# Block 3 of a four-block model: fusion with five batches under way, two convolutions moved, chunk products parted

**Profile.** One profiled execution on the slowest core, in us unless ns is written; L12 is line 12 of the kernel. 1 busy time (PEld: TensorE's weight loads), 2 busy tenths in 40 slices (PEclk: granted clock), 3 DMA queues, 4 the chain that ended last, 5 costly groups with the idle time before them and its releaser, 6 DMA issues. The chain is left out here.

```text
span 2889.2 us, 44054 instructions
## 1 busy us (share of the span) xinstructions
PE 2125.6 (74%) x15996; PEld 1090.1 (38%) x15996; DVE 1844.0 (64%) x2951; ACT 1167.1 (40%) x2397; POOL 426.7 (15%) x575
## 2 busy tenths in 40 slices
PE   4476778732538768888868766997778797678798
PEld 3011113421328612222235211886533344555454
DVE  6688887656844387878624588332555495856565
ACT  3699994310002136666643322233433101135433
POOL 3000000000551122222210341113500000000100
PEclk9788889855769969999977777998989799867799
DMA  8512110000345512222100000221112312200000
GB/s 289 103 23 44 22 22 1 14 9 0 105 142 154 147 31 39 51 48 39 27 13 0 21 31 9 98 91 41 42 53 75 102 70 71 67 4 1 22 1 30
DMA packets 146759, 155.28 MB, mean 54 GB/s; under 512 B 53136, under 2 KB 122338, under 8 KB 146586
## 3 DMA queue, kind: packets, MB, share of 16 engines
q1 hardware_dynamic: 131936, 119.71, 16.1%
q0 software_dynamic: 12928, 25.47, 3.6%
q10 hardware_dynamic: 1728, 7.87, 0.7%
HBM read 87.29 MB, written 68.55 MB: 54 GB/s over the span
## 5 line engine op out<-in xcount | busy, mean ns | idle before, releaser
L786 DVE TENSOR_REDUCE a_nmax<-a_first 128x2 f32<-128x1024 f32 x256 | 307.3, 1219 | 87.7 <-PE a_first L883 71.2
L381 ACT ACTIVATE a_E<-a_scores,a_nmax 128x512 f32<-128x512 f32 x512 | 343.3, 726 | 21.7 <-DVE a_nmax L340 21.4
L864 ACT ACTIVATE a_E<-a_scores 128x512 f32<-128x512 f32 x512 | 278.2, 597 | 159.3 <-PE a_scores L897 141.8
L340 DVE TENSOR_REDUCE a_nmax<-a_scores 128x2 f32<-128x1024 f32 x256 | 300.3, 1217 | 37.0 <-PE a_scores L398 35.5
L398 PE MATMUL a_scores<-a_Vh,a_Kh 48*128 48x512 bf16 x512 | 113.7, 461 | 132.4 <-ACT a_E L381 101.4
L897 PE MATMUL a_scores<-a_Qh,a_Kh 51*128 51x512 bf16 x512 | 143.1, 398 | 51.5 <-ACT a_E L864 39.1
L409 PE MATMUL a_out<-a_E,a_QS 128*32 128x512 f32 x1024 | 165.9, 727 | 2.7 <-DVE a_QS L350 2.6
L883 PE MATMUL a_first<-a_Kh,a_Qh 48*128 48x512 bf16 x512 | 122.2, 419 | 34.6 <-DVE a_nmax L786 23.9
L1885 PE MATMUL a_ps_q<-a_yT,a_selI 32*128 32x512 f32 x128 | 101.7, 885 | 57.5 <-DVE a_state L1943 34.1
L910 PE MATMUL a_out<-a_E,a_V 128*32 128x512 f32 x1024 | 143.0, 632 | 0.4 <-POOL a_V L720 0.2
L398 PEld LDWEIGHTS a_scores<-a_Vh,a_Kh 48*128 48x128 bf16 x512 | 24.8, 96 | 304.2 <-ACT a_E L381 218.3
(11 more groups left out here) (464 smaller groups left out, 4644.4 us busy)
## 6 DMA issues: line engine op xcount, KB each, us to landing
f_up<-in_L_up SPq DMA_DIRECT2D x32, 256.0 KB, 2.9
slots<-zeros ACTq DMA_DIRECT2D x12, 640.0 KB, 15.4
a_rows_k<-a_parts SPq DMA_DIRECT2D x16, 384.0 KB
a_Kh<-a_rows_k SPq DMA_DIRECT2D x16, 384.0 KB, 5.8
a_Vh<-a_rows_v SPq DMA_DIRECT2D x16, 384.0 KB, 9.4
a_Qh<-a_rows_q SPq DMA_DIRECT2D x32, 192.0 KB, 4.6
a_Kh<-a_rows_k SPq DMA_DIRECT2D x32, 192.0 KB, 5.1
f_xe<-slots SPq DMA_DIRECT2D x40, 128.0 KB, 2.0
```

The costliest lines, as they stand in the source:

```text
L340: v.tensor_reduce(nmax[:, rd % 2, r1, :, q], ps_s[u % 3][:], AX.X, ALU.max, negate=True).then_inc(S["max_ready"], 1)
L381: m = a.activation(E[:, u % NE, x], ps_s[u % 3][:, x], ACT.Exp, bias=nmax[:, rd % 2, r1, x, q:q + 1], accum_out=Z[:, rd % 2, r1, x, q:q + 1])
L786: v.tensor_reduce(out, ps_f[u % 2][:], AX.X, ALU.max, negate=True).then_inc(S["max_ready"], 1)
L864: a.activation(E[:, u % NE, x], ps_s[x][:], ACT.Exp, scale=SCALE).then_inc(S["exp_ready"], 1)
```

**Timings so far.**

| | us |
|---|---|
| time, median of 3 | 2881.85 |
| the profiled execution | 2890.78 |
| its span in the profile | 2889.2 |
| TensorE busy in the span | 2125.6 |
| VectorE busy | 1844.0 |
| ScalarE busy | 1167.1 |
| GpSimd busy | 426.7 |

**Computes.**

```python
q, k, v = silu(conv4(h @ Wq)), silu(conv4(h @ Wk)), silu(conv4(h @ Wv))
beta = sigmoid(h @ Wb)
# delta rule in chunks of 32: q, k normalised, v and k scaled by beta
attn = inverse(I + strict_lower(kb @ k.T))          # by 31 steps of substitution
u, w = attn @ v, attn @ kb
for chunk in chunks:                                # scan over the state S
    a_loc = lower(q @ k.T); u = u - w @ S
    o = q @ S + a_loc @ u;  S = S + k.T @ u
ms = multiscale_conv(v, taps 3, 15, 31) @ kernel_mix_w @ channel_mixer_w
gate = concat(h, mean|ms|, mean|o|, mean|v|)        # means by head
wts = softmax(gelu(gate @ fusion_w1 + b1) @ fusion_w2 + b2)   # 3 per head
out = wts0 * ms + wts1 * o + wts2 * v
out = out * rsqrt(mean(out * out) + 1e-5) * o_norm_w
x = x + out @ Wo
```

**Patch.** In `chunk_inputs3` the sums of squares of q and k go to two blocks of 32 rows instead of being added into 8 rows, and their inverse roots are spread from two blocks of 32 rows; the chunk products `quads` are parted in two halves with semaphores of their own. In the solve stage TensorE convolves six batches instead of eight, and ScalarE instead of VectorE makes the transposed copies of the inverse. The last two batches' convolutions go, two taps at a time, between the products of `chunk_scan3`; `eye` is loaded a stage earlier, and the loads of q are issued ahead by ScalarE with a semaphore for each batch. `fusion3` has a new order with six steps of different batches in each turn, three buffers for the branches and `o`; the features are padded to 32 columns and held twice, the three weighting products are one instruction, and the division by the softmax sum is folded into the normalisation. The rest of the diff moves buffers.

```diff
@@ chunk_inputs3
-                        m = pe.matmul(ps_b[0:8, :], hm8[:, n], sq[:, n], start=(n == 0), stop=(n == 1))
+                        m = pe.matmul(ps_b[32 * n:32 * n + 32, :], hm[:], sq[:, n], start=True, stop=True)
...
-                        m = pe.matmul(ps_n[:, n], sp8[:, n], rs[:], start=True, stop=True)
+                        rows = slice(32 * n, 32 * n + 32)
+                        m = pe.matmul(ps_n[:, n], sp8[rows], rs[rows], start=True, stop=True)
...
                     proj(b, 2)
                     if b:
-                        quads(b - 1)
+                        quads_a(b - 1)
                     sums(b)
                     if b + 1 < NB:
                         proj(b + 1, 0)
+                    if b:
+                        quads_l(b - 1)
+                    if b + 1 < NB:
                         proj(b + 1, 1)
                     spread(b)
@@ solve_and_convolve3
-                v.memset(M[:].rearrange("p t c e -> p t (c e)")[:, :, 0:CH * CH:CH + 1], 1.0)
-                v.drain()
-                for t in range(NG):
-                    v.tensor_copy(MT[:, t], M[:, t].rearrange("p c e -> p e c")).then_inc(S["solved"], 1)
+                v.memset(M[:].rearrange("p t c e -> p t (c e)")[:, :, 0:CH * CH:CH + 1], 1.0).then_inc(S["inverted"], 1)
...
-                for b in range(NB):
+                for b in range(CONV3):                    # CONV3 = 6
...
+                    if b == CONV3 - 2:
+                        a.wait_ge(S["inverted"], 1)
+                        for t in range(NG):
+                            a.copy(MT[:, t], M[:, t].rearrange("p c e -> p e c")).then_inc(S["solved"], 1)
@@ chunk_scan3
+                    def taps_of(i):
+                        b, j = CONV3 + i // 8, i % 8
+                        if j == 0 and b > CONV3:
+                            pe.wait_ge(S["ms_read"], b - CONV3)
+                        for s in range(2 * j, min(2 * j + 2, MIXED3)):
+                            m = pe.matmul(ps_m[:], G[:, s], VT[:, b, PAD3 - s:PAD3 - s + T], start=(s == 0),
+                                          stop=(s == MIXED3 - 1))
+                        if j == 7:
+                            m.then_inc(S["ms_done"], 1)
...
                             solve(i + 1)
+                        taps_of(i)
                         step_matrices(i)
...
+                    for b in range(NB):
+                        a.dma_start(AQ[:, b, 1].rearrange("p n c -> p (n c)"), spill["q"][b]).then_inc(q_loaded[b], 16)
...
-                            v.wait_ge(S["q_loaded"], NB * 16 if b >= NB - RING3 else (b + RING3) * 16)
+                            v.wait_ge(q_loaded[b], 16)
@@ fusion3
+        def turns(i):
+            return [b if 0 <= b < NB else None for b in (i + 2, i + 1, i, i - 1, i - 2, i - 3)]
...
+            @block.tensor                                 # order in a turn, each step where its batch exists
+                for i in range(-2, NB + 2):
+                    b_in, b_hid, b_sum, b_norm, b_out, b_add = turns(i)
+                    turn(b_in, 0); turn(b_in, 1); turn_features(b_hid); logits(b_sum)
+                    turn(b_in, 2); turn_out(b_out); hidden(b_hid); project(b_out)
+            @block.scalar
+                    branch(b_in, 0); branch(b_in, 1); features(b_hid); roots(b_norm); exponentials(b_sum)
+                    branch(b_in, 2); out_turned(b_out); hidden(b_hid); squares(b_sum)
+            @block.vector
+                    features(b_in, 0); features(b_in, 1); gaps(b_sum); normalise(b_norm); add_out(b_add)
+                    sums(b_sum); features(b_in, 2); square_sums(b_sum)
...
-                    for c in range(2):
-                        m = pe.matmul(ps_h[:, c], W1f[:, c * 128:(c + 1) * 128], FT[:], start=False, stop=True)
+                    for c in range(2):
+                        rows = slice(32 * c, 32 * c + 32)
+                        m = pe.matmul(ps_h[:, c], W1f[rows, c * 128:(c + 1) * 128], FT[rows], start=False, stop=True)
```

More of the change, by code:

```diff
@@ L2449, in attention3 @@
         MK2 = k.sb("a3_MK2", [C, C])
-        D = k.sb("a3_D", [C, NB, T])
+        eye = k.sb("a3_eye", [128, 32])
+        G = k.sb("a3_G", [C, MIXED3, C])
         mats = nc.dram_tensor("a3_mats", (NB, 4, NC3, 32, 32), F32, kind="Internal").ap()
         invs = nc.dram_tensor("a3_invs", (NB, 4, NC3, 32, 32), F32, kind="Internal").ap()
[L2453 to L2463, removed]
+        kw = Core(nc, ExitStack())
+        with kw.ctx:
             consts = [kw.sb("a3_W", [C, 4, C]), kw.sb("a3_cwr", [128, 3, 4, C]), kw.sb("a3_MKT", [C, 3, C]),
-                      kw.sb("a3_CM", [C, C]), taps, kw.sb("a3_hm8", [128, 2, 8]), kw.sb("a3_sp8", [8, 2, 128]),
+                      kw.sb("a3_CM", [C, C]), taps, kw.sb("a3_hm", [128, 32]), kw.sb("a3_sp", [64, 128]),
                       kw.sb("a3_low", [128, 32]), kw.sb("a3_incl", [128, 32])]
@@ L2476, in attention3, with load_ring @@
             chunk_inputs3(nc, g, consts, consts_loaded, VT, G, MK2, spill, mats)
-            kw.ctx.close()
+        MS, OT = k.sb("a3_MS", [C, NB, T]), k.sb("a3_OT", [C, NB, T])
+        kr = Core(nc, ExitStack())
+        with kr.ctx:
+            D = kr.sb("a3_D", [C, NB, T])
+            ring = [kr.sb(f"a3_{n}", [128, RING3, 2, T]) for n in ("lka", "lvk")]
+            ring_loaded = nc.alloc_semaphore("a3_ring_loaded")
+            def load_ring(sp):
+                for b in range(RING3):
+                    load_chunks3(sp, spill, ring, b, ring_loaded)
+                sp.dma_start(eye[:], w["L3_eye32"]).then_inc(ring_loaded, 16)
             solve_and_convolve3(nc, g, VT, G, taps, MS, D, mats, invs, load_ring)
-        OT = k.sb("a3_OT", [C, NB, T])
-        chunk_scan3(nc, g, w, OT, spill, invs, VT, taps, D, MS, MK2, ring, ring_loaded)
+            chunk_scan3(nc, g, OT, spill, invs, VT, taps, D, MS, MK2, G, eye, ring, ring_loaded)
         fusion3(nc, g, w, VT, MS, OT)
+CONV3 = 6
+RING_LOADS = (2 * 3 + 1) * 16
 RING3 = 3
@@ L2581, in spread, with quads, quads_a, quads_l @@
                     for n in range(2):
-                        m = pe.matmul(ps_n[:, n], sp8[:, n], rs[:], start=True, stop=True)
+                        rows = slice(32 * n, 32 * n + 32)
+                        m = pe.matmul(ps_n[:, n], sp8[rows], rs[rows], start=True, stop=True)
                     m.then_inc(S["spread_done"], 1)
-                def quads(b):
-                    s = b % 2
-                    pe.wait_ge(S["kb_ready"], b + 1)
[L2588 to L2595, removed]
+                def quads(b, out, left, right):
+                    for n in range(NC3):
+                        cs = slice(32 * n, 32 * n + 32)
+                        for h in range(4):
+                            hs = slice(32 * h, 32 * h + 32)
+                            m = pe.matmul(out[hs, cs], left[hs, cs], right[hs, cs], start=True, stop=True)
+                    return m
+                def quads_a(b):
+                    pe.wait_ge(S["kb_ready"], b + 1)
+                    pe.wait_ge(S["a_masked"], b)
+                    quads(b, ps_a, kb[:], y[:, b % 2, 1]).then_inc(S["a_done"], 1)
+                def quads_l(b):
+                    pe.wait_ge(S["normed"], b + 1)
+                    pe.wait_ge(S["l_masked"], b)
+                    quads(b, ps_l, y[:, b % 2, 1], y[:, b % 2, 0]).then_inc(S["l_done"], 1)
                 pe.wait_ge(consts_loaded, NLD)
@@ L2642, in _ @@
                         a.wait_ge(S["rs_ready"], b)
[L2643 removed]
+                    a.activation(nrm[:], ps_b[0:64, :], ACT.Sqrt, bias=small[:]).then_inc(S["roots_ready"], 1)
             @block.vector
@@ L3019, in _, with turn, turn_features, hidden @@
             def _(pe):
[L3020 to L3030, removed]
+                def turn(b, n):
+                    i = 3 * b + n
+                    if i >= 2:
+                        pe.wait_ge(S["br_ready"], i - 1)
+                    x = (MS[:, b], OT[:, b], VT[:, b, PAD3:PAD3 + T])[n]
+                    for r in range(R):
+                        m = pe.transpose(ps_t[i % 2][:, r * 128:(r + 1) * 128], by_row(x)[:, r], g.ident[:])
+                    m.then_inc(S["turned"], 1)
+                def turn_features(b):
+                    pe.wait_ge(S["F_ready"], b + 1)
+                    if b:
+                        pe.wait_ge(S["FT_ready"], b)
+                    for r in range(R):
+                        m = pe.transpose(ps_f[:, r * 128:(r + 1) * 128], F[:, r], g.ident[:])
+                    m.then_inc(S["F_turned"], 1)
+                def hidden(b):
                     if b:
@@ L3096, in _ @@
-                turn_out(NB - 1)
-                project(NB - 1)
+                for i in range(-2, NB + 2):
+                    b_in, b_hid, b_sum, b_norm, b_out, b_add = turns(i)
+                    if b_in is not None:
+                        turn(b_in, 0)
+                        turn(b_in, 1)
+                    if b_hid == 0:
```

(108 more changed lines are left out.)

205 lines of the change are left out of this document (88 added, 117 removed).

**Predicted.** It gave each of four block 3 stages its own limit, mainly TensorE work and issue, VectorE, or a chain between engines. Gains of 12 + 22 + 4 + 22 = 60 us gave 2822 us, range 2788 to 2852.

**Effect.** Faster: a run takes 2.8% less time than it did.

The changed kernel took 2798.8 us, the median of 4 runs (2793.1 to 2811.5), against 2880.9 us before: a ratio of 0.9717, with a 95% interval of 0.9676 to 0.9758. It is faster by about 82 us; 2822 us was forecast.

A forecast was written before the change was run, and what follows sets the result against it.

The forecast's parts named there:

- a hole of 21 us: Chunk inputs: TensorE idles 21.0 us before the second half, put down to issue; parting the burst should hide half or more.
- the spreading of the norms: Chunk inputs: with separate 32-wide column and row groups that can overlap, the spread's 17.6 us could halve.
- The discount: Chunk inputs: spreading waits behind one more burst and the chain reciprocal, spread, product, transposes remains, so 12 us was taken.
- the norm sums: Chunk inputs: said to use separate 32-wide groups that can overlap, with no saving of their own given.
- The limit: Solve and convolve: eight convolutions hold TensorE 106.8 us of 114; with six it needs some 27 less and VectorE ends the stage.
- the wait for the constant `eye`: Start of the stage after solve and convolve: this wait goes, counted within the 22 us gain without its own size.
- both fit, but tightly: Chunk matrices, 98 us: TensorE's 61.8 us plus 27 more and VectorE's 81.1 fit; gain 4 us.
- The earlier loads of q: Chunk matrices: the earlier loads take away a few waits; the stage was counted at 4 us gain.
- counter-case: Chunk matrices take the moved convolution's full 27 us, low-clock fusion lengthens 10 us: about 2897 us; slower given 0.02.
- a chain through three engines: Fusion, 138 us: a chain round three engines, TensorE close behind; five batches under way break it; gain 22 us.
- The mis-sized term: Fusion: once the chain is broken, about 12.5 us of TensorE a turn is left at the granted clock of 0.66.

**Why the prediction was right in direction and low in size.**

The main cause of the 82 us: in the chunk inputs and in the fusion the change took both work and idle time from TensorE, which sets the pace there. TensorE's busy time fell from 159.6 to 135.7 us in the chunk inputs and from 111.2 to 91.7 us in the fusion, where its granted clock rose from 0.66 to 0.80, and the stages went from 193.8 to 157.3 us and from 138.4 to 102.8 us, 72 us together. The solve stage and the chunk matrices, between which the convolution was moved, gave 8.6 us between them.

**Chunk inputs: 12 us forecast, 36.5 measured.** The prediction named two sources: a hole of 21 us, which is idle time in the middle of each batch's burst of small products, of which half or more should go, and the spreading of the norms, 17.6 us, which could halve. Those two come to about 19 us, and it took 12, because spreading would wait behind one more burst and because the chain through reciprocal, spread and transposes stays. Three steps were off. The discount was wrong: with the products put back together alone the stage grew by 17.0 us, and with the norms back in 8 rows alone by 13.1 us, while TensorE's busy time rose by 13.9, so the chain had slack. The hole was put too low: it went from 21.0 to 1.6 us. And the norm sums were named without a term: they went from 21.1 to 8.4 us, the largest fall in busy time of the stage. Part of that is the clock. Before the change the pair of norm products behind the burst took 1.88 us in a turn without a hole, and 3.58 us, at a granted clock of 0.50, after holes of 3.54 and 3.75 us. The two experiments make 30.1 of the 36.5 us. The other 6.4 show only when both are undone, and that wasn't run.

**Solve and convolve: 22 us forecast, 24.0 measured.** The limit was read rightly. TensorE's eight convolutions ended the stage before, 15.5 us after VectorE's last tap at 2393.7 us, VectorE lost 4.1 us of its own work, and VectorE ends the stage now. With all eight convolutions put back it took 106.2 us in place of 86.3. One term was no gain: the wait for the constant `eye` at the next stage's start. While VectorE waited for it, the first inverse was already 3.9 us on its way, and VectorE needs that next. The wait went out of this stage and came back in the chunk matrices.

**Chunk matrices: a gain of 4 us forecast, a loss of 15.4 measured.** The step that failed is "both fit, but tightly": busy times of 61.8 plus 27 us for TensorE and 81.1 us for VectorE fit into 98 us only if neither waits for the other, but the two hand work to each other 16 times. With all eight convolutions back in the solve stage this stage took 103.8 us instead of 115.3, so the moved ones cost some 11 us here; the same code scatters from 112.8 to 119.1 us. The other 4 us are the part of the inverse's load that had run beside the wait for `eye`. The earlier loads of q, counted as a gain, came out about even: they held the first load of an inverse up by 6 us, with TensorE's first products 9.8 us after the issue and 3.7 us with the loads spread out, and they ended VectorE's waits for q, 9.7 us before the change, of which 6.6 lay behind the start.

The prediction's counter-case had the mechanism of the moved convolution, with its full 27 us. Its 2897 us leaves out the 12 us of the chunk inputs; by its own terms it comes to 2885.

**Fusion: 22 us forecast, 35.6 measured.** The prediction saw a chain through three engines that five batches under way would break, and this is right: TensorE's idle time in the stage fell from 27.2 to 11.1 us, and with the old fusion under the new stages ahead the stage took 142.3 us, at a granted clock of 0.66 to 0.77 in its middle turns. The mis-sized term is the turn: 12.5 us of TensorE work at the old clock of 0.66, where a middle turn takes 9.8 us at 1.00. The clock rose with the new order; with one gap of 0.8 to 1.7 us added to each turn it fell to 0.84, and the turn grew to 11.5 us. TensorE's own savings count too: with the two feature products made to share their rows they took 0.85 us longer, and a turn grew by 0.9 us.

The total came out within the range, 2799 us against 2822, and that is in part luck, because the misses partly cancelled: 38 us more than forecast in the chunk inputs and the fusion, 19 us less in the chunk matrices. Without the miss in the chunk matrices the sum would have come to about 2780 us, an estimate from the stage table, and outside the range.

**What to carry to other kernels.**

Ask of each pipelined stage whether one engine is busy through nearly all of a turn; if it is, count all its spared work and holes in full, and don't discount them for a chain that has slack. If TensorE is that engine and is busy nine tenths of the time at a reduced clock, an order in which it never waits may bring back the clock as well: price the new turn at both clocks. In the fusion 16 us of the gain were idle time and 19.5 us busy time, of which the paired products, 0.85 us in each of eight turns, make about 7; the other 13 are put down to the clock, an estimate. And work moved into a stage whose engines hand results to each other is not free because the busy times still fit; nor are loads that are issued early free, if the first load that is waited for shares the DMA engines with them. A wait that another one runs beside is no gain when it goes alone.

**What the runs showed of the hardware.**

- **Small gaps and the granted clock.** One gap of 0.8 to 1.7 us in each fusion turn of 11.5 us went with a granted clock of 0.84 in the middle turns, none with 1.00; the old fusion, with TensorE busy 13.5 of 15 us, had 0.61 to 0.83. But a stretch without gaps can be slow as well. With the feature products sharing their rows, TensorE was busy 10.0 of 10 us from 2510 to 2520 us at 0.50, which is 1.2 GHz, and from 2530 us on at 1.00, which is 2.4 GHz:

```profile
2510.00:2520.00 10.00, 10.00 (x36) 7.12 (x34) 6.17 (x13) 7.80 (x12) 0.00 (x0) 0.50 0.00 0
```

  The kernel after had 0.77 and 0.72 in two early stretches with TensorE busy 8.9 and 10.0 of 10 us; in the run of the same fusion code in which only the loads of q were spread, the same turns had 0.83 and 1.00, with TensorE busy 8.9 us in both. That goes with fusion stages of 103 and 98 us. What decides between the two the runs don't show.
- **Products that the clock hardly shortens.** The hidden layer's products read their moving operand with a stride of four elements. They took 31.2 us in the old fusion at 0.66 and 30.1 us in the new one at 0.80, and a middle turn at 1.00 still holds 3.8 us of them:

```profile
L3034 PE MATMUL a3f_ps_h<-XT,a3f_W1x 128*128 128x512 f32 x32 | 31.2, 1109 | 0.0
...
L3077 PE MATMUL a3f_ps_h<-XT,a3f_W1x 128*128 128x512 f32 x32 | 30.1, 1073 | 0.0
```

- **Parallel products on blocks of 32.** Two products of 32 rows each took 1.13 us for both, two that share their rows 1.98 us. The Trainium skill describes this in TensorE: Matmul & The Clock Gate, section Part 3: Packing small matmuls — row/col tiling, with a speedup of 3.07 for four blocks of 32 rows; the pair here gained a factor of 1.75, and the traces agree with the mechanism.
- **Holes in long bursts.** 128 products of 32 by 32 in a row (256 records and 256 weight loads) stopped for up to 3.8 us in most turns, with nothing that the profile shows to wait for. Bursts of 64, with the norm sums and a projection of 4.7 us between them, had no hole; the 1.6 us left in the stage are in the last batch, whose halves follow each other. What TensorE's sequencer lacks in these holes no run here shows. The Trainium skill, Advanced Engine Details and Errata, section ISA Cache, tells of 32KB, on TensorE 128KB, in lines of 256 instructions, and of only two lines. Whether fetching instructions is the cause was not tried.
